# A scale search with four buffers and a longer lag, and its square behind the tile's square, in a fused attention and MLP kernel

**Profile.** One profiled execution on the slowest core, in us unless ns is written; L12 is line 12 of the kernel. 1 busy time (PEld: TensorE's weight loads), 2 busy tenths in 40 slices (PEclk: granted clock), 3 DMA queues, 4 the chain that ended last, 5 costly groups with the idle time before them and its releaser, 6 DMA issues.

```text
span 1758.6 us, 20467 instructions
## 1 busy us (share of the span) xinstructions
PE 1523.8 (87%) x6524; PEld 710.6 (40%) x6524; DVE 1251.2 (71%) x1707; ACT 1033.8 (59%) x1361; POOL 818.4 (47%) x598
## 2 busy tenths in 40 slices
PE   4676767867898998999898989989989899999998
PEld 3343434433343434444343434434434344444443
DVE  4996979789778787778787877887788762232322
ACT  1865666666766666666757576767575733333332
POOL 4566686754253535354544444454535352222222
PEclk9898989988899999999999999999999999999999
DMA  3023232221243434343434333434433334444342
GB/s 108 2 89 114 90 113 90 87 72 55 74 158 141 155 145 161 149 160 134 156 131 155 143 144 156 156 141 149 164 147 147 144 150 155 157 155 173 142 180 102
DMA packets 59104, 230.56 MB, mean 131 GB/s; under 512 B 6192, under 2 KB 23088, under 8 KB 43184
## 3 DMA queue, kind: packets, MB, share of 16 engines
q1 hardware_dynamic: 40688, 212.12, 31.7%
q10 hardware_dynamic: 16320, 15.73, 2.9%
q0 software_dynamic: 2048, 2.10, 0.6%
HBM read 135.43 MB, written 94.50 MB: 131 GB/s over the span
## 4 chain that ended last, share of the span: by engine, by line
DVE 32%; PE 25%; issue 21%; ACT 11%; POOL 9%; DVEq 1%; ACTq 1%; DMA 0%; SPq 0%; POOLq 0%
DVE q_dif L359 10%; DVE err L364 7%; ACT q_left L308 6%; PE bank L849 4%; PE bank L853 4%; PE bank L850 4%; DVE res L1276 3%; POOL g_lo L639 3%; ACT mix L1049 3%; PE bank L837 2%; PE bank L839 2%; PE bank L838 2%; DVE g_hi L1269 2%; POOL emb_next L540 2%; ACT q_dif L313 2%
## 5 line engine op out<-in xcount | busy, mean ns | idle before, releaser
L639 POOL TENSOR_TENSOR g_lo<-mix,g_hi 128x512 bf16<-128x512 f32 x256 | 414.1, 1617 | 763.6 <-DVE g_hi L1269 763.6
L313 ACT ACTIVATE q_dif<-q_dif,neg_top 128x1024 f32<-128x1024 f32 x256 | 294.0, 1148 | 302.7 <-DVE q_dif L359 296.1
L849 PE MATMUL bank<-pj_w,g_hi 128*128 128x512 bf16 x1024 | 392.3, 383 | 22.3 <-POOL g_lo L639 20.8
L850 PE MATMUL bank<-pj_w,g_hi 128*128 128x512 bf16 x1024 | 390.8, 382 | 0.0
L1269 DVE TENSOR_SCALAR g_hi<-mix 128x512 bf16<-128x512 f32 x256 | 126.1, 492 | 351.4 <-ACT mix L1049 349.9
L359 DVE SCALAR_TENSOR_TENSOR q_dif<-q_left,w_norm 128x1024 f32<-128x1024 uint8 x256 | 333.8, 1304 | 1.7
L1044 ACT ACTIVATE mix<-bank,c_bias 128x512 f32<-128x512 f32 x256 | 173.5, 678 | 270.0 <-PE bank L839 269.9
L364 DVE TENSOR_REDUCE err<-q_dif 128x16 f32<-128x1024 f32 x256 | 309.5, 1210 | 0.0
L308 ACT ACTIVATE q_left<-w_norm,q_max 128x1024 uint8<-128x1024 f32 x256 | 289.2, 1136 | 16.2 <-DVE w_norm L351 16.1
L853 PE MATMUL bank<-pj_w,g_lo 128*128 128x512 bf16 x1024 | 294.1, 379 | 0.0
L1276 DVE SCALAR_TENSOR_TENSOR res<-bank,res 128x512 f32<-128x512 f32 x256 | 174.0, 742 | 50.2 <-PE bank L853 50.2
(11 more groups left out here) (160 smaller groups left out, 1989.4 us busy)
## 6 DMA issues: line engine op xcount, KB each, us to landing
acc_dram<-res SPq DMA_DIRECT2D x62, 1026.0 KB, 5.2
res<-acc_dram SPq DMA_DIRECT2D x62, 1026.0 KB, 5.6
x_sb<-x_dram SPq DMA_DIRECT2D x62, 768.0 KB, 6.7
out<-res SPq DMA_DIRECT2D x16, 1024.0 KB, 4.3
x_dram<-x_sb SPq DMA_DIRECT2D x16, 768.0 KB, 4.1
w_next<-w_fc ACTq DMA_DIRECT2D x15, 256.0 KB, 3.7
w_next<-w_proj ACTq DMA_DIRECT2D x15, 256.0 KB, 4.2
w_raw<-w_fc ACTq DMA_DIRECT2D x15, 256.0 KB, 2.8
```

Source lines behind the costliest of these rows:

```text
L313: act.activation(q_dif[:, s % RING, :], q_dif[:, s % RING, :], ACT.Square, bias=neg_top[:, s:s + 1]).then_inc(q_sq_ready, 1)
L639: pool.tensor_tensor(g_lo[:, j % GR, :], act_g[:, j % GR, :], g_hi[:, j % GR, :], ALU.subtract).then_inc(g_lo_ready, 1)
L849: pe.matmul(bank[O_BANK + k][:], ghi, w_h, start=(c == 0), stop=False)
L850: pe.matmul(bank[O_BANK + k][:], ghi, w_l, start=False, stop=False)
```

**Timings so far.**

| what | value |
|---|---|
| time, median of 3 runs | 1762.79 us (1759.31 to 1764.26) |
| profiled execution, its own time | 1760.49 us |
| its span | 1758.6 us |
| TensorE busy | 1523.8 us (87%) |
| VectorE busy | 1251.2 us (71%) |
| ScalarE busy | 1033.8 us (59%) |
| GpSimd busy | 818.4 us (47%) |

**Reference program.**

```python
for s in SHRINKS:                       # 16 factors, 0.4 to 1.0
    scale = base * s
    deq = jnp.clip(jnp.round(wb / scale), -QMAX, QMAX) * scale
    err = jnp.sum((deq - wb) ** 2, axis=-1, keepdims=True)
    upd = err < best_err
    best_err = jnp.where(upd, err, best_err)
    best_scale = jnp.where(upd, scale, best_scale)
...
h = jnp.maximum(turbo_linear(x, w_fc), 0.0)     # x @ wq.T, 512 -> 2048
return turbo_linear(h * h, w_proj)              # 2048 -> 512
```

**Modification.** The rings of `q_left` and `q_dif` get four buffers instead of three. ScalarE squares the difference of step s - 2 in slot s (before: s - 1), after the rounding of step s + 1 (before: ahead of it); VectorE sums step s - 3 (before: s - 2). The search has one slot more, 18, which stands beside slot 17. In an MLP tile ScalarE now does: relu, the search's rounding, the tile's square, the high half of C where there is one, the search's square. VectorE does the low halves of C ahead of the search's first step of that tile.

```diff
-SLOTS = NS + 2
-RING = 3
+SQUARE_LAG, SUM_LAG = 2, 3
+SLOTS = NS + SUM_LAG
+RING = 4
...
-MIX_SLOTS = (((8,), (9,), (10,), (11,), (12,), (13,), (14,), (15,), (16,), (17,)),
+MIX_SLOTS = (((8,), (9,), (10,), (11,), (12,), (13,), (14,), (15,), (16,), (17, 18)),
              ((0,), (1,), (2,), (3,), (4,), (), (5,), (6,), (), (7,)),
              ((0,), (1,), (2,), (3,), (4,), (5,), (6,), (7,), (8,), (9, 10, 11)))
-MLP_SLOTS = ((12, 13), (14,), (15,), (16,), (17,), (),
+MLP_SLOTS = ((12, 13), (14,), (15,), (16,), (17, 18), (),
              (0,), (1,), (2,), (3, 4), (5,), (6,), (7, 8), (9,), (10,), (11,))
...
-        def act_shrink(act, u, s):
+        def act_next_round(act, u, s):
 
             if s == 0:
                 act_round(act, u, 0)
-            if 1 <= s < NS + 1:
-                act_square(act, u, s - 1)
             if s + 1 < NS:
                 act_round(act, u, s + 1)
+
+        def act_last_square(act, u, s):
+
+            if SQUARE_LAG <= s < NS + SQUARE_LAG:
+                act_square(act, u, s - SQUARE_LAG)
+
+        def act_shrink(act, u, s):
+
+            act_next_round(act, u, s)
+            act_last_square(act, u, s)
...
-            if 2 <= s < NS + 2:
-                r = s - 2
+            if SUM_LAG <= s < NS + SUM_LAG:
+                r = s - SUM_LAG
                 dve.wait_ge(q_sq_ready, u * NS + r + 1)
...
                     for s in slots[0:1]:
-                        act_shrink(act, unit, s)
+                        act_next_round(act, unit, s)
                     square(n, t)
                     if j % HC == 0 and (more or j < TILES - HC):
                         take_x(n + j // HC + 1, (j // HC + 1) % 2)
                         if last_body and j == TILES - HC:
                             take_y(1 - par, ph + 1)
+                    for s in slots[0:1]:
+                        act_last_square(act, unit, s)
                     for s in slots[1:]:
                         act_shrink(act, unit, s)
...
-                    for s in slots[0:1]:
-                        dve_shrink(dve, unit, s)
                     if j % HC == 0 and (more or j < TILES - HC):
                         low_of_x(n + j // HC + 1, (j // HC + 1) % 2)
                         if last_body and j == TILES - HC:
                             low_of_y(1 - par, ph + 1)
-                    for s in slots[1:]:
+                    for s in slots:
                         dve_shrink(dve, unit, s)
```

**Effect.**

| | before | after |
|---|---|---|
| median of four runs | 1763.29 us (1759.31 to 1764.26) | 1721.97 us (1720.52 to 1723.73) |
| span of the profiled execution | 1758.6 us | 1718.7 us |
| mixer stage, up to the low half of the first phase's y (`cy`) | 456.6 us | 462.2 us |
| three searching MLP phases, up to the last `cy` | 997.9 us | 952.4 us |
| last phase and end | 304.1 us | 304.1 us |

What follows compares the result with a forecast made beforehand. It took TensorE's idle, some 110 us in the three searching MLP phases, as all to be won there. Phases minus 60 (65 and 10 gained, 15 back), mixer plus 10: minus 50, so 1713 us, range 1682 to 1752.

Steps and rivals of the forecast that it cites:

- The rival outcome: Searching MLP phases: C's waits become equal g_hi and g_lo waits, selecting tile and mixer exposed, 1796 us; slower overall 0.09.
- C's waits of 65 us: TensorE's waits for VectorE's low half of C over twelve searching bodies, about 65 us; nearly all would go.
- the smaller waits: TensorE's waits for g_lo in the searching MLP phases would shrink a little: 10 us.
- The forecast's ceiling: Three searching MLP phases: some 110 us of TensorE idle is all that can be won there.
- the second sum at the selecting tile: Error sum 15 stands 1.2 us before select and norm, twelve times; VectorE can't hide all: 15 us back.
- the mixer loses 10 us: Even mixer steps: last square behind gate_x, VectorE waits about 2.4 us, eight times; freed ScalarE stalls return half: plus 10.

**Why the forecast of 1713 us came near, and which of its steps failed.**

The forecast was 1713 us, 50 us faster; the change took 1721.97 us, 41 us faster (ratio 0.9775, interval 0.9764 to 0.9786). That the two lie 9 us apart is in part luck: two terms missed by 16 and 30 us, in opposite directions.

**The main cause.** Before the change, TensorE waited 62.0 us in the three searching phases for the low half of C and 20.8 us for `g_lo`, because ScalarE held back the tile's square, and with it everything behind, until VectorE had the search's difference. The longer lag ends the hold; so does the new order in the tile, in which ScalarE does the tile's square before it waits for the difference. After the change these waits are 1.5 us and none. Of the 88 us in all, 46 us came back, nearly all as one new wait, for the quantized weights `w_q` (44.6 us). Shown by runs: the lag and buffers alone gave 1697.52 us, the order alone 1699.05 us, both all but free of the old waits (3.4 and 2.3 us for C, none for `g_lo`). The rival outcome, that the waits for C turn into waits for `g_hi` and `g_lo` of the same size (1796 us), didn't come: TensorE had no such wait left.

**That C's waits of 65 us would nearly all go: right in size, its reason too narrow.** They fell by 60.5 us. The forecast gave as a reason that the low half goes ahead of a difference and a sum on VectorE. With just that order put back the kernel took 1715.27 us and still waited only 1.4 us for C. It was enough that ScalarE's work came earlier. Whether ScalarE's order alone, without VectorE's, would do it on the old lag was not tried.

**That the smaller waits shrink by 10 us: too small, by 16 us.** Those for `g_lo`, the weights' low halves and the rest fell from 26 us to nothing. The forecast's ceiling, some 110 us of TensorE idle in these phases, was read from one stretch of 180 us; over all three phases TensorE was idle for 89 us.

**That the second sum at the selecting tile gives back 15 us, for want of room on VectorE: the failed term.** What came back was 44.6 us of waits, at the weight transposes, 30 us more than forecast. The forecast followed the delay to the select and the norm and stopped there; it should have gone on through GpSimd's chain to `w_q` and asked how much room TensorE had left. There was none: before, in the body near 800 to 850 us, `w_q` ended 0.05 us before the transposes began, and the weight loads already waited for it, 0.5 us in each of nine bodies. So whatever TensorE gained up to that point of a body turned into a wait (it arrives 2.2 us sooner), and the chain itself came later by 1.8 us: 0.9 us from the select; the rest from two GpSimd operations that each took 1.0 us longer, half of which was made up between them, where a pause of 0.4 us went and the `g_lo` took 1.3 us instead of 2.1. Together that is 4.05 us in each of eleven bodies. With one sum at the selecting tile instead of two the kernel took 1703.62 us and waited 3.23 us. With the transposes behind the tile's 12 matmuls, 2.6 us later in TensorE's list, it took 1686.36 us.

**A term put at nothing without a word: TensorE's clock.** It counts for little in this sum. The granted clock over the searching phases was 0.98 before and 0.97 after, and TensorE's time outside its waits (the span of the phases less the waits of its matmuls) went from 909.8 to 906.3 us. It counts between the runs: that time was 893.2 us with the lag alone (clock 0.99), 897.0 us with the order alone (0.98) and 885.2 us with the later transposes (1.00). So of the 36 us that the later transposes gained in these phases, 15 us are waits and 21 us lie outside them. Behind a wait of 4.05 us matmuls ran at 0.43 us apiece instead of 0.21 us, in the body near 840 us until about 844.8, and the eight transposes took 1.97 us; with the later transposes, behind 1.47 us, they took 1.09 us in every such body. The Trainium skill, "TensorE: Matmul & The Clock Gate", Part 1, says that the default state is throttled and activity releases the throttle; the trace agrees, with 0.43 us apiece behind the wait and 0.21 us from then on. No run holds the clock and changes the waits, so the 21 us are put down to the clock from the traces, and not isolated.

**That the mixer loses 10 us: right in kind, too large.** It lost 5.6 us. The last sum waits for the square that now stands behind `gate_x`, but 1.77 us in the step near 200 us and 7.1 us in four waits in all, not 19 us in eight. The eight was a miscount: the mixer has eight steps, and four of them are even. With the old lag and order there the mixer took 458.1 us, with the lag alone 464.1 us, before the change 456.6 us: most of the loss belongs to the lag.

**Why both together do less than either.** They cure the same waits, so the second adds nothing to the gain. What it adds is delay. In the body near 800 to 850 us, `w_q` ended 1.4 us later than with the lag alone: the select came 0.6 us later, and GpSimd's operations from there on took 0.8 us more, which is the `w_q` itself (3.32 us against 2.52). The operation ahead of it was longer too (3.34 us against 2.35), but the `g_lo` before that one was shorter by as much (2.40 us against 3.54). The searching phases then took 24 us longer than with the lag alone, 11 us of it in waits and 13 us outside them, with a granted clock of 0.97 against 0.99. With the sum moved off the selecting tile, the searching phases of the changed kernel took 935.2 us, those of the order alone 934.8 us; what the lag still cost was the mixer's 4 us. What GpSimd's longer `w_q` costs by itself is read from the traces, not isolated by a run.

**What to carry to other kernels.**

When a change lets the fullest engine run ahead, look for the next thing it needs in the same period and how much room it had: a producer that was just in time before becomes the new wait, and the gain up to that point is spent there. A short wait of the weight loads for that producer is a sign of it. Try each half of a two-part change alone; two cures for one wait don't add, and here their costs did. For a once-per-period job of the fullest engine, a place later in its list can be worth more than a faster chain ahead of it: 36 us here, against 18 us.

**What the runs showed of the hardware.**

VectorE's difference, which reads two tiles, and a GpSimd operation that reads two don't overlap freely. With the lag alone, GpSimd's `w_q` had started first and the difference took 3.37 us where 1.21 us is usual; it ended 1.1 us after `w_q` did (timeline, GpSimd's and VectorE's row):

```profile
830.85 2.52 POOL L432 TENSOR_TENSOR w_q<-w_raw,w_clip 128x1024 f32<-128x1024 f32 x1
...
831.09 3.37 DVE L368 SCALAR_TENSOR_TENSOR q_dif<-q_left,w_norm 128x1024 f32<-128x1024 uint8 x1
```

After the whole change the difference had started first (at 837.09, for 2.17 us), and `w_q` took 3.32 us, ending 2.2 us behind it. The Trainium skill, "GPSIMD Engine Reference", Key points, says that GpSimd shares its SBUF interfaces with VectorE and contends with its instructions of two SBUF inputs; the traces agree. In each of these two kernels the same times stand in all eleven bodies with a search beside `w_q`, and before the change, where no difference was under way with it, `w_q` took 2.35 us in each. So a shift of a microsecond in one list decides which of the two engines pays, here GpSimd in the chain that TensorE waited for.

And TensorE's clock made a wait's cost uneven. After the change 4.05 us of idle time had the lower level behind it (0.83 granted between 838 and 848 us), and the transposes ran at it in ten of the twelve bodies. With the lag alone TensorE waited 2.9 us in each of eleven bodies, and the cost differed from body to body. In one the clock stayed at 1.00 and the eight transposes took 1.09 us; in the next they took 1.97 us, and in seven of the twelve they took 1.45 us or more:

```profile
833.42 1.09 PE L445 MATMUL bank<-ident,w_q 128*128 128x128 f32 x8 [2.91 <-POOL w_q L432]
...
910.62 1.97 PE L445 MATMUL bank<-ident,w_q 128*128 128x128 f32 x8 [2.91 <-POOL w_q L432]
```

So the length of this one wait doesn't settle the level behind it. Before the change, most or all of the transposes ran at the lower level in five of twelve bodies, where the matmuls had no wait for `w_q` at all. The window around the wait, after the change (span, then busy us and count of TensorE, its weight loads, VectorE, ScalarE and GpSimd, then granted clock and DMA):

```profile
838.00:848.00 10.00, 6.48 (x27) 3.78 (x28) 7.77 (x8) 5.34 (x7) 7.96 (x5) 0.83 0.75 259
```

and with the lag alone, around the first of the two waits above:

```profile
830.00:840.00 10.00, 7.09 (x38) 3.52 (x37) 9.90 (x8) 7.83 (x10) 7.38 (x5) 1.00 0.82 289
```
